# A fused attention and soft mixture-of-experts block: the output projection in three f16 products instead of fp32

**Trace summary.** How to read it: one execution, slowest core, us unless ns; L and a number is a source line. 1 busy time by engine, 2 the same in 40 slices (tenths; PEclk the granted TensorE clock), 3 DMA queues, 4 the chain that set the end, 5 groups by cost and what they waited for, 6 DMA issues and landing times.

```text
span 1036.5 us, 20300 instructions
## 1 busy us (share of the span) xinstructions
PE 866.1 (84%) x5940; PEld 350.2 (34%) x5940; DVE 783.3 (76%) x2345; ACT 724.0 (70%) x1041; POOL 749.4 (72%) x1195
## 2 busy tenths in 40 slices
PE   4479999788888888888889798888888978896875
PEld 2222333233333232323334233323332323354553
DVE  6666789787887787877887688788786954577755
ACT  0268878778686858686777678686868796853664
POOL 4997899786878778786878687878877842435544
PEclk9679999998989899999999899999999989998998
DMA  4353545364746455455646364646564658286993
GB/s 115 78 106 77 102 94 111 77 133 106 133 112 125 99 113 123 101 127 106 138 87 129 74 132 112 126 97 129 113 115 105 127 117 159 67 226 195 292 360 108
DMA packets 328022, 130.78 MB, mean 126 GB/s; under 512 B 280032, under 2 KB 323840, under 8 KB 327936
## 3 DMA queue, kind: packets, MB, share of 16 engines
q1 hardware_dynamic: 317152, 120.23, 52.5%
q10 hardware_dynamic: 10784, 9.58, 2.9%
HBM read 37.49 MB, written 25.17 MB: 60 GB/s over the span
## 4 chain that ended last, share of the span: by engine, by line
POOL 26%; issue 25%; PE 21%; ACT 13%; DVE 12%; DMA 1%; POOLq 1%; SPq 1%; ACTq 0%; DVEq 0%
POOL rn L507 8%; ACT res L662 7%; PE coll_ps L853 6%; PE f L879 4%; PE score L836 3%; POOL xr L580 3%; PE f L976 2%; POOL rstd L507 2%; POOL yrstd L507 2%; PE b L931 2%; POOL xrn L507 2%; PE b L879 1%; PE score L1080 1%; ACT res L773 1%; DVE obn L1552 1%
## 5 line engine op out<-in xcount | busy, mean ns | idle before, releaser
L662 ACT ACTIVATE res<-score 128x1024 f32<-128x1024 f32 x512 | 490.1, 1028 | 136.0 <-PE score L836 135.4
L507 POOL TENSOR_TENSOR rn<-sums,minus_half 128x32 f32<-128x32 f32 x64 | 360.5, 5632 | 30.3 <-DVE sums L1247 30.3
L853 PE MATMUL coll_ps<-res,vpad 128*32 128x512 f32 x2048 | 271.2, 609 | 0.0
L836 PE MATMUL score<-stack 64*128 64x512 f16 x1024 | 178.0, 401 | 72.7 <-ACT res L662 71.7
L836 PEld LDWEIGHTS score<-stack 64*128 64x128 f16 x1024 | 38.5, 94 | 243.6 <-ACT res L662 194.9
L879 PE MATMUL f<-wqk_hi,zT 128*128 128x512 f16 x256 | 91.4, 399 | 0.0
L513 POOL TENSOR_TENSOR yvar<-ymv,ln_eps 128x1 f32<-128x1 f32 x64 | 14.7, 230 | 100.0 <-DVE ymv L1308 99.2
L879 PE MATMUL f<-wv_hi,zT 128*128 128x272 f16 x256 | 69.0, 329 | 20.6 <-DVE v_raw L1227 18.8
L1243 DVE TENSOR_REDUCE sums<-sqg 128x32 f32<-128x512 f32 x64 | 43.6, 682 | 49.9 <-ACT sqg L708 49.9
L853 PEld LDWEIGHTS coll_ps<-res,vpad 128*32 128x32 f32 x2048 | 45.1, 109 | 87.0 <-issue 67.0
L507 POOL TENSOR_TENSOR xrn<-xss,minus_half 128x1 f32<-128x1 f32 x64 | 39.1, 610 | 47.8 <-DVE xss L1337 47.8
(11 more groups left out here) (184 smaller groups left out, 1750.0 us busy)
## 6 DMA issues: line engine op xcount, KB each, us to landing
xs<-in_L_attn_x_dram SPq DMA_DIRECT2D x64, 128.0 KB, 3.0
xr<-in_L_attn_x_dram SPq DMA_DIRECT2D x64, 128.0 KB, 2.3
x_scratch<-x SPq DMA_DIRECT2D x64, 128.0 KB, 2.1
combine_scratch<-combT SPq DMA_DIRECT2D x16, 512.0 KB, 3.5
out_dram<-res ACTq DMA_DIRECT2D x16, 512.0 KB, 4.5
stack<-x_scratch SPq DMA_DIRECT2D x8, 512.0 KB, 5.7
stack<-combine_scratch SPq DMA_DIRECT2D x8, 512.0 KB, 6.3
res<-x_scratch SPq DMA_DIRECT2D x8, 512.0 KB, 6.4
```

The source lines that it names most:

```text
L507: return nc.gpsimd.tensor_tensor(dst, src, minus_half[:, 0:n], ALU.pow)
L662: nc.scalar.activation(res[:, u, 2 * t:2 * t + 2, :], score_ps[t][:, :, :], ACT.Sigmoid, bias=-THRESH * SHARP, scale=SHARP).then_inc(sig_d ...
L836: last = nc.tensor.matmul(score_ps[t][:, odd, :], stack[rows, b % 2, 1, pair, k * P:(k + 1) * P], stack[rows, b % 2, 0, pair, :], start=Tr ...
L853: last = nc.tensor.matmul(coll_ps[32 * q:32 * q + 32, :], vpad[:, b % 2, k, pair, HD * odd:HD * odd + 2 * HD], res[:, 2 * (w // 2) + q // ...
```

**Starting point.**

| what | value |
|---|---|
| time, median of 3 runs | 1042.21 us (1041.36 to 1043.47) |
| the profiled execution's own time | 1038.26 us |
| its span | 1036.5 us |
| mean granted TensorE clock | 0.936 of full speed |
| PE busy | 866.1 us (84%) |
| DVE busy | 783.3 us (76%) |
| POOL busy | 749.4 us (72%) |
| ACT busy | 724.0 us (70%) |
| PEld busy | 350.2 us (34%) |
| output projection on PE (L931) | 248 recorded passes, 68.5 us busy, 399 ns each |

**Computes.**

```python
# x: (16, 512, 256) fp32, 16 heads of 16
x_norm = layernorm(x) * ln_w + ln_b
q, k = l2norm(heads(x_norm @ Wq)), l2norm(heads(x_norm @ Wk))
v = heads(x @ Wv)
resonance = sigmoid((q @ k.T - THRESH) * SHARP)                # per head, 512 x 512
modulation = resonance * (q @ gq)[..., :, None] * (k @ gk)[..., None, :]
collapse = modulation @ v                                      # -> (16, 512, 256)
attn = collapse @ Wo + bo                                      # the output projection
x1 = layernorm(x + attn)
x_out = layernorm(x1 + soft_moe(x1))     # 16 experts of 16 slots, softmax over slots and over tokens
```

**Patch.** Wo is kept as two f16 tensors, the rounded part of 1024 Wo and the remainder; they are made once, in slot 1, from a copy that is loaded into `logitT`. The gated sums are written in fp32 into `gate_q`, in place, with a scale that is 1024 times larger than before, and then split by DVE into a rounded f16 part and a remainder (`split_sums`, a copy and a subtraction). The output projection is six f16 matmuls per chunk (three products for each of two contraction halves) instead of two fp32 ones. DVE's sum y now also scales the PSUM result by 1/1024 squared, in the same instruction. The PSUM bank of the weighted sums is released as before by the multiplication; PE's wait ahead of the projection and ACT's wait ahead of the next gates are on the split.

```diff
--- before.py
+++ after.py
@@ -85,7 +85,7 @@
         ln_eps = sb("ln_eps", [P, 1])
         wqk_hi, wqk_lo = sb("wqk_hi", [P, KC, 2 * D], F16), sb("wqk_lo", [P, KC, 2 * D], F16)
         wv_hi, wv_lo = sb("wv_hi", [P, KC, D + H], F16), sb("wv_lo", [P, KC, D + H], F16)
-        wo = sb("wo", [P, KC, D])
+        wo_hi, wo_lo = sb("wo_hi", [P, KC, D], F16), sb("wo_lo", [P, KC, D], F16)
         mu_hi, mu_lo = sb("mu_hi", [P, KC, ES], F16), sb("mu_lo", [P, KC, ES], F16)
         wv_sum = sb("wv_sum", [P, D + H])
         lnw_scaled = sb("lnw_scaled", [P, KC])
@@ -135,7 +135,7 @@
         wv = res[:, 2, 0, :].rearrange("p (k n) -> p k n", k=KC)
         mu_whole = res[:, 2, 1, :].rearrange("p (k n) -> p k n", k=KC)
         gate_q = sb("gate_q", [P, 2, T])
-        coll = sb("coll", [P, 2, 2, T])
+        coll = sb("coll", [P, 2, 2, 2, T], F16)
 
         xr = sb("xr", [P, 4, D])
         y = sb("y", [P, 2, D])
@@ -156,6 +156,7 @@
         rmin = sb("rmin", [P, 2, TC])
         csum = sb("csum", [P, 2, TC])
         logitT = sb("logitT", [P, 2, KC, T])
+        wo_whole = logitT[:, 0, :, 0:D]
         cmin = sb("cmin", [P, KC])
         esum = sb("esum", [P, 2, KC])
         disp = sb("disp", [P, 2, KC, TC, P], F16)
@@ -210,6 +211,7 @@
         xnT_loaded = [sem(f"xnT_loaded{k}") for k in range(2)]
         sc_ready, sig_done, pv_done = sem("sc_ready"), sem("sig_done"), sem("pv_done")
         gate_ready, gate_copied, coll_done = sem("gate_ready"), sem("gate_copied"), sem("coll_done")
+        coll_split, wo_split = sem("coll_split"), sem("wo_split")
         wo_ready, xb_ready = sem("wo_ready"), sem("xb_ready")
         y_step, yrstd_ready, y_scale, v1_step = sem("y_step"), sem("yrstd_ready"), sem("y_scale"), sem("v1_step")
         x1_ready, r1_ready = sem("x1_ready"), sem("r1_ready")
@@ -647,7 +649,7 @@
                     weight(gq_col[n * HD:(n + 1) * HD, 0:1], gq.unsqueeze(1))
                 weight(mu_whole, mu.rearrange("(k p) e s -> p k (e s)", p=P))
                 weight(scale_col[:], scale.unsqueeze(0).broadcast_to([P, 1]))
-                weight(wo[:], Wo.rearrange("(k p) n -> p k n", p=P))
+                weight(wo_whole, Wo.rearrange("(k p) n -> p k n", p=P))
                 weight(bo_all[:], bo.unsqueeze(0).broadcast_to([P, D]))
                 weight(gamma_all[:], gamma.unsqueeze(0).broadcast_to([P, D]))
                 weight(beta_all[:], beta.unsqueeze(0).broadcast_to([P, D]))
@@ -715,8 +717,8 @@
                         half = j // 2
                         act.wait_ge(gate_ready, per_batch(i, 2 * b + half + 1, 2))
                         if b >= 1:
-                            act.wait_ge(coll_done, per_batch(i, 2 * (b - 1) + half + 1, 2))
-                        nc.scalar.activation(gate_q[:, half, :], f1[:, :], ACT.Copy, scale=1.0 / (GATE_SCALE * W_SCALE * W_SCALE))\
+                            act.wait_ge(coll_split, per_batch(i, 4 * (b - 1) + 2 * half + 2, 4))
+                        nc.scalar.activation(gate_q[:, half, :], f1[:, :], ACT.Copy, scale=1.0 / (GATE_SCALE * W_SCALE))\
                             .then_inc(gate_copied, 1)
                     b = s // TC - 3
                     if batch_ok(b) and j == 1:
@@ -913,7 +915,7 @@
                 def output_projection(i, c):
                     b, j = c // TC, c % TC
                     if j == 0:
-                        pe.wait_ge(coll_done, per_batch(i, 2 * b + 2, 2))
+                        pe.wait_ge(coll_split, per_batch(i, 4 * b + 4, 4))
 
                     if c >= WO_TAIL:
                         if c == WO_TAIL + 1:
@@ -927,9 +929,13 @@
                         pe.wait_ge(mu_split, 3)
                     elif c == 1:
                         pe.wait_ge(y_step, 1)
+                    if c == 0:
+                        pe.wait_ge(wo_split, 2)
+                    tokens = slice(j * P, (j + 1) * P)
                     for k in range(KC):
-                        last = nc.tensor.matmul(wo_bank(c), coll[:, b % 2, k, j * P:(j + 1) * P], wo[:, k, :],
-                                                start=(k == 0), stop=(k == KC - 1))
+                        for n, (part, w) in enumerate(((0, wo_hi), (0, wo_lo), (1, wo_hi))):
+                            last = nc.tensor.matmul(wo_bank(c), coll[:, b % 2, k, part, tokens], w[:, k, :],
+                                                    start=(k == 0 and n == 0), stop=(k == KC - 1 and n == 2))
                     last.then_inc(wo_ready, 1)
 
                 def b0_emptied(i, s):
@@ -1288,17 +1294,31 @@
                 def gate_sums(i, b, half):
                     dve.wait_ge(pv_done, per_batch(i, 4 * (TC * b + 2 * half + 2), 4 * TC))
                     dve.wait_ge(gate_copied, per_batch(i, 2 * b + half + 1, 2))
+                    nc.vector.tensor_tensor(gate_q[:, half, :], coll_ps[:, :], gate_q[:, half, :], ALU.mult)\
+                        .then_inc(coll_done, 1)
+
+                def split_sums(i, b, half):
+                    dve.wait_ge(coll_done, per_batch(i, 2 * b + half + 1, 2))
                     if b >= 2:
                         dve.wait_ge(wo_ready, per_batch(i, TC * (b - 1), TC))
-                    nc.vector.tensor_tensor(coll[:, b % 2, half, :], coll_ps[:, :], gate_q[:, half, :], ALU.mult)\
-                        .then_inc(coll_done, 1)
+                    nc.vector.tensor_copy(coll[:, b % 2, half, 0, :], gate_q[:, half, :]).then_inc(coll_split, 1)
+                    dve.wait_ge(coll_split, per_batch(i, 4 * b + 2 * half + 1, 4))
+                    nc.vector.tensor_tensor(coll[:, b % 2, half, 1, :], gate_q[:, half, :], coll[:, b % 2, half, 0, :], ALU.subtract)\
+                        .then_inc(coll_split, 1)
+
+                def split_wo():
+                    nc.vector.tensor_scalar(wo_hi[:], wo_whole, W_SCALE, None, ALU.mult).then_inc(wo_split, 1)
+                    dve.wait_ge(wo_split, 1)
+                    nc.vector.scalar_tensor_tensor(out=wo_lo[:], in0=wo_whole, scalar=W_SCALE, in1=wo_hi[:],
+                                                   op0=ALU.mult, op1=ALU.subtract).then_inc(wo_split, 1)
 
                 def residual(i, c, step):
 
                     if step == 0:
                         dve.wait_ge(wo_ready, per_slot(i, c + 1))
                         dve.wait_ge(xb_ready, per_slot(i, c + 1))
-                        nc.vector.tensor_tensor(y[:, c % 2, :], wo_bank(c), xr[:, c % 4, :], ALU.add).then_inc(y_step, 1)
+                        nc.vector.scalar_tensor_tensor(out=y[:, c % 2, :], in0=wo_bank(c), scalar=1.0 / (W_SCALE * W_SCALE), in1=xr[:, c % 4, :],
+                                                       op0=ALU.mult, op1=ALU.add).then_inc(y_step, 1)
                     if step == 1:
                         dve.wait_ge(y_step, per_slot(i, 3 * c + 1, 3))
                         nc.vector.bn_stats(ybn[:, c % 2, :], y[:, c % 2, :]).then_inc(y_step, 1)
@@ -1464,6 +1484,12 @@
                         gate_values(i, s + 4)
                     if chunk_ok(s - 5):
                         first_norm(i, s - 5)
+                    if j == 2 and batch_ok(b):
+                        split_sums(i, b, 0)
+                    if j == 0 and batch_ok(b - 1):
+                        split_sums(i, b - 1, 1)
+                    if s == 1:
+                        split_wo()
 
                     if chunk_ok(s + 6):
                         sum_squares(i, s + 6)
```

**Estimate beforehand.** No engine was taken to bound the kernel alone; ACT, PE and DVE wait on one another. Per batch -0.6 us from PE, +0.2 split, +0.2 y's: -0.2, over 16 batches -3 us, so 1039 us, range 1026 to 1054.

**After the run.** The kernel now needs 0.58% more time.

| | before | after |
|---|---|---|
| time, median of 20 runs each | 1041.17 us (1034.13 to 1044.86) | 1046.48 us (1041.97 to 1050.79) |
| after / before | | 1.0058, 95% interval 1.0044 to 1.0072 |
| profiled execution: its own time, span | 1038.26 us, 1036.5 us | 1050.66 us, 1048.9 us |
| mean granted TensorE clock in it | 0.936 | 0.915 |
| PE, DVE, ACT, POOL busy | 866.1, 783.3, 724.0, 749.4 us | 867.0, 817.7, 724.7, 763.4 us |

The kernel became about 5 to 6 us slower; 3 us faster had been forecast.

What follows compares the result with a forecast made beforehand.

Steps and rivals of the forecast that it cites:

- There it fills the wait for rstd of about 1 us and pushes the rest by some 0.2 us.: First split, in DVE's fullest stretch: fills the wait for rstd of about 1 us, delays the rest some 0.2 us.
- PE's gain: Output projection on PE: 0.3 us less per chunk, counted in two slots per batch whose next scores ACT awaits, 2 x 0.3.
- the y's: DVE's residual sums y: under 0.1 us more for each y, +0.2 us per batch.
- The split of the first half, in the third slot: The other split on DVE, estimated 1.15 us: swallowed by the 3 us wait for the squares in the next slot.
- The durations of copy and subtraction: Each split on DVE, 128x512: subtraction about 0.69 us, copy less, estimated 1.15 us together, 37 us in all.
- the worry that PE stands for y: In the rival: y is late already and PE stands for it, so 1.15 us per batch or more stays.
- The rival named: Waits on DVE don't swallow the splits: 18 us less 8 of gain, about 1052 us; slower had chance 0.36.
- Its gain of 8 us: In the rival's sum for the whole kernel: 8 us of gain taken off the splits' 18 us, giving about 1052 us.

**Why the prediction was wrong.**

**The main cause.** The gated sums are split in two places of a batch of four slots, and the split in the batch's first slot costs more than the f16 products bring, mostly because the copy and the subtraction on DVE hold up POOL, for whose result DVE waits next. Added alone to the fp32 kernel this split made it 1.0117 times as long (1053.14 us); the f16 projection without any split took 1036.08 us, ratio 0.9960. With the split left out in that slot alone, the f16 kernel took 1039.18 us (0.9988); with both splits the change came to 1.0058 (1.0044 to 1.0072).

**The step that failed: "There it fills the wait for rstd of about 1 us and pushes the rest by some 0.2 us."** In that slot DVE has work for 11.7 of 13.1 us, and about 1 us of its idle time is the wait for rstd, a factor of a layer norm that POOL makes. The prediction took POOL's time for rstd as given. But the split holds POOL: two operations on one column that took 0.19 us each took 0.49 and 0.65 us beside the copy and the subtraction, and rstd came 0.78 us late. The wait went from 0.99 to 0.71 us, not to nothing, and of 1.06 us of new work 0.79 stayed. In the other half of the batches one POOL operation took 1.01 us instead of 0.55, the wait went from 0.95 to 0.44 us and 0.56 stayed. With the split replaced by two reductions that kept DVE 1.18 us, POOL's operations stayed at 0.19 us, the slot grew by 0.1 to 0.2 us, which is what had been predicted for the split, and the kernel took 1043.31 us (ratio 1.0030). The fp32 kernel with the split in that place took 1053.14. Of both times some 2 us lie in fourth slots that are 16.9 us long instead of 16.4, and not in the first slots.

The Trainium skill, page "SBUF — State Buffer", section "Who interferes with whom", says that a DVE operation with two SBUF inputs contends with GpSimd's reads, that copies and casts can take the shared ports as well, that `tensor_reduce` on trn2 does not, and that the one that comes second is blocked until the first has ended. The traces agree on who is held: POOL ends with the copy and with the subtraction (0.49 and 0.65 us), and beside the reductions it takes 0.19 us. On the order they agree less closely, as the operation held by the copy is recorded 0.02 us ahead of it (429.99 and 430.01). By that rule rstd would be late whenever the split falls on POOL's operations ahead of it. In the kernel before, three of them lie in the 1.1 us where the split was put.

**PE's gain was counted twice.** The prediction took 0.3 us per chunk and let it show in two slots of a batch. The 0.3 us is right: from the first matmul of the projection to the next scores it was 1.06 us before and 0.76 us after:

```profile
426.21 1.13 PE L931 MATMUL b<-wo,coll 128*128 128x256 f32 x4
427.27 0.61 PE L836 MATMUL score<-stack 64*128 64x512 f16 x4
```

```profile
434.82 0.28 PE L937 MATMUL b<-wo_hi,coll 128*128 128x256 f16 x1 [0.47 <-DVE logit L1378]
...
435.58 0.60 PE L838 MATMUL score<-stack 64*128 64x512 f16 x4
```

With the f16 projection and no split it showed in one slot of four, the third, which took 13.1 us instead of 13.4. Elsewhere PE waited it away at least in part: its weight loads stood for y 53.6 us in that kernel between 200 and 840 us, against 46.6 before. Alone the products brought 0.40% or 4 us, and 10 us (2 x 0.3 x 16) had been counted; the y's had been charged 0.2 us per batch and cost nothing, 0.41 us before and after.

**The sum with what was measured.** Per batch the prediction had -0.6 us from PE, +0.2 from the split and +0.2 from the y's. The runs showed about -0.25, +0.7 (0.79 in half of the batches, 0.56 in the other) and nothing. That is an estimate of 7 us over 16 batches, and 5 to 6 were measured.

**What was right.** The split of the first half, in the third slot, is swallowed by DVE's wait for the squares in the slot behind it: that wait went from 36.3 to 24.5 us in the stretch of 200 to 840 us and back to 36.2 without the split, and leaving that split out won nothing (ratio 1.0077 against 1.0058). The durations of copy and subtraction (0.42 and 0.69 us) were right, and so was the worry that PE stands for y: its weight loads did so for 69.2 us instead of 46.6. The rival named, with both splits not swallowed because y is late and 1052 us, came nearer in its sign and was right in that a split stays; but it is one split of the two, and most of it stays because POOL is held, as reductions of the same length in its place were almost swallowed. Its gain of 8 us doesn't fit the 10 of the sum either, and was 4.

**Not the clock.** The f16 kernels ran at a lower granted clock, about 0.915 against 0.936 in the profiled executions, and 0.901 to 0.923 against 0.914 to 0.938 over all timed runs beside one another. But at 0.914, without the split in the first slot, the f16 kernel was 7 us faster than the change at 0.915. Without splits it was the fastest at 0.917, and with both splits and fp32 products the kernel was slow at 0.934 (1049.00 us). What the lower clock takes from the gain wasn't isolated.

**What stays open.** Whether the f16 products would win with the split in another place of the first slot, behind the wait for rstd, wasn't run. Under both kinds of products the kernel with both splits came out shorter than with the second split alone (1.0058 and 1.0077; 1.0086 and 1.0117). The intervals overlap, and whether the split in the third slot helps a little isn't settled; under f16 products, with the first slot's split left out, it cost about 0.3% (0.9988 against 0.9960), with overlapping intervals too.

**What to carry to other kernels.**

A wait can be filled with new work only if the work doesn't delay what the wait is for. Before work is put on DVE in front of a wait for POOL, see what POOL runs at that moment: in this kernel a copy to f16 and a subtraction with two SBUF inputs held even POOL's smallest operations until they had ended, and reductions didn't (9 us of 1041 for about the same time of DVE). And a gain on an engine that takes turns with others counts only in the slots whose next consumer really waits for it, here one of four; elsewhere it can turn into waiting.

**What the runs showed of the hardware that had not been expected.**

POOL operations on one column stretched from 0.19 to 0.65 us under a DVE subtraction of 0.69 us, while DVE's own operations kept their length (0.42 and 0.69 us). Starts show it as well as durations: 0.72 us from the second held operation to the next one (430.56 to 431.28) instead of 0.26 (422.19 to 422.45).

The kernel after met PE's low clock in other slots than the kernel before. This is the second slot of a batch of the kernel after, with the granted clock at 0.74 (about half of it at 1.2 GHz instead of 2.4):

```profile
269.53:282.75 13.22, 12.75 (x76) 6.57 (x78) 9.38 (x32) 5.26 (x7) 11.25 (x18) 0.74 0.78 147
```

It takes 13.22 us, where the second slot from 441.01 to 452.46, all of it at full speed, takes 11.45. Of the thirteen second slots between 160 and 832 us five had a lowered clock in this execution, two at 0.74 and 0.75, which are 1.7 to 1.8 us longer, and three at 0.85 and 0.86, which are 0.3 to 0.8 us longer; in the kernel before it were two. Single executions of one kernel differ by up to 11 us (1034.13 to 1044.86 us before), and this may be part of it.
